# Norms in two column halves, a choice of experts from the logits, constant products of two widths, and a new order of the pieces

**Trace summary.** The page is one execution under the profiler, slowest core; times in us unless marked ns, Lnnn a source line. Parts: engine busy times, 40 slices in busy tenths (PEclk is TensorE's granted clock), DMA queues, the critical chain, the costliest instruction groups (busy, mean ns, idle before and its releaser), DMA issues.

```text
span 2806.8 us, 57509 instructions
## 1 busy us (share of the span) xinstructions
PE 2480.7 (88%) x23862; PEld 1651.5 (59%) x23862; DVE 1559.5 (56%) x3302; ACT 1222.0 (44%) x2086; POOL 461.5 (16%) x319
## 2 busy tenths in 40 slices
PE   4999799789999979977899988997899998898688
PEld 2574456676658445666565734567655663566657
DVE  3336857446543686733664377572465449665265
ACT  3345155363343525544434542554543452454442
POOL 0002511211000161121100034012200006202120
PEclk9998899998998889988999988998999999999998
DMA  6000000552000000056200000007510000003610
GB/s 238 2 2 1 1 9 8 178 161 78 18 2 1 1 1 9 8 145 188 83 18 1 1 1 5 6 10 219 163 41 11 2 1 1 1 3 95 198 50 9
DMA packets 79300, 137.90 MB, mean 49 GB/s; under 512 B 18112, under 2 KB 65344, under 8 KB 78144
## 3 DMA queue, kind: packets, MB, share of 16 engines
q1 hardware_dynamic: 74512, 121.56, 13.9%
q0 software_dynamic: 4384, 10.36, 1.2%
q10 hardware_dynamic: 144, 2.29, 0.2%
HBM read 118.05 MB, written 16.12 MB: 48 GB/s over the span
## 4 chain that ended last, share of the span: by engine, by line
PE 58%; DVE 15%; SPq 7%; issue 7%; ACT 6%; DMA 3%; POOL 2%; DVEq 0%; ACTq 0%
SPq L2783 4%; PE psum L232 3%; SPq L2784 3%; PE psum L238 3%; DVE tmp L2384 3%; PE psum L2505 3%; PE psum L534 2%; PE psum L3224 2%; PE psum L556 2%; PE psum L517 2%; PE psum L904 2%; DMA moe_weights<-expert_d 2%; PE psum L1494 2%; PE psum L567 2%; PE psum L1449 2%
## 5 line engine op out<-in xcount | busy, mean ns | idle before, releaser
L3224 PEld LDWEIGHTS psum<-consts 128*128 128x128 f32 x1876 | 254.8, 204 | 107.5 <-issue 105.6
L3224 PE MATMUL psum<-consts 128*128 128x128 f32 x1876 | 285.9, 295 | 0.0
L2505 PE MATMUL psum<-tmp,moe_weights 128*128 128x128 f32 x1440 | 191.0, 286 | 43.4 <-DMA moe_weights<-expert_d 40.7
L2505 PEld LDWEIGHTS psum<-tmp,moe_weights 128*128 128x128 f32 x1440 | 177.9, 200 | 55.0 <-issue 37.0
L2412 POOL TENSOR_TENSOR tmp<-tmp 128x1024 f32<-128x1024 f32 x64 | 182.3, 2857 | 140.2 <-DVE tmp L2384 140.2
L2384 DVE TENSOR_TENSOR_SCAN tmp<-tmp 128x1024 f32<-128x1024 f32 x64 | 174.5, 2732 | 0.8
L261 ACT ACTIVATE tmp<-psum 128x512 f32<-128x512 f32 x104 | 62.1, 597 | 219.1 <-PE psum L232 219.0
L203 ACT ACT_TABLE_LOAD x105 | 134.7, 1283 | 20.3 <-PEq L3277 18.5
L2537 PE MATMUL psum<-moe_weights,tmp 128*128 128x128 f32 x720 | 99.8, 291 | 43.8 <-DMA moe_weights<-expert_d 42.0
L1555 ACT COPY tmp<-psum 128x512 f32<-128x512 f32 x128 | 74.8, 586 | 110.6 <-PE psum L1481 110.1
L2537 PEld LDWEIGHTS psum<-moe_weights,tmp 128*128 128x128 f32 x720 | 91.4, 203 | 53.2 <-issue 48.2
(11 more groups left out here) (410 smaller groups left out, 5357.1 us busy)
## 6 DMA issues: line engine op xcount, KB each, us to landing
moe_weights<-expert_d SPq DMA_DIRECT2D x360, 192.0 KB, 2.7
moe_weights<-moe_d SPq DMA_DIRECT2D x4, 4120.0 KB, 12.7
results<-tmp SPq DMA_DIRECT2D x24, 256.0 KB, 3.1
tmp<-sorted SPq DMA_DIRECT2D x8, 512.0 KB, 4.5
tmp<-sorted SPq DMA_DIRECT2D x8, 448.0 KB, 5.6
weights<-weights_d SPq DMA_DIRECT2D x1, 2243.0 KB, 25.3
weights<-weights_d ACTq DMA_DIRECT2D x1, 2232.0 KB, 15.8
consts<-consts_d SPq DMA_DIRECT2D x1, 2102.5 KB, 15.7
```

Source lines behind the costliest of these rows:

```text
L2505: mm = eng.matmul(k.banks[s][:, at:at + 128], self.part(name, q, j, c), self.turned(self.EACH * q + j), start=True, stop=True)
L3224: eng.matmul(bank[:, 0:128], k.const("centre"), k.const("ident"), start=True, stop=True)
```

**Starting point.**

| | before |
|---|---|
| median of 3 runs | 2816.53 us (2789.32 to 2821.97) |
| profiled execution, its own time | 2808.64 us |
| its span in the trace | 2806.8 us |
| PE, matmuls | 2480.7 us busy, 88%, 23862 records |
| DVE | 1559.5 us busy, 56%, 3302 instructions |
| ACT | 1222.0 us busy, 44%, 2086 instructions |
| POOL | 461.5 us busy, 16% |
| mean granted TensorE clock | 0.936 |
| chain that ended last, by engine | PE 58%, DVE 15%, SP queue 7%, issue 7%, ACT 6%, DMA 3%, POOL 2% |

**Task.**

```python
def _layernorm(x, axis=-1, eps=1e-05):
    m = jnp.mean(x, axis=axis, keepdims=True)
    v = jnp.var(x, axis=axis, keepdims=True)
    return (x - m) / jnp.sqrt(v + eps)
...
    x = x + _L0_ffn_ref(_layernorm(x, axis=-1), ...)
    x = x + _L1_attn_ref(_layernorm(x, axis=-1), ...)
...
    # the gate of L2_ffn (L3_ffn adds a bias to the logits and keeps the two probabilities as they are)
    scores = jax.nn.softmax(xf @ gate_w.T, axis=-1)
    expert_weights, expert_indices = jax.lax.top_k(scores, K)          # K = 2
    expert_weights = expert_weights / jnp.sum(expert_weights, axis=-1, keepdims=True)
```

**Change tried.**

`HalfNorm` replaces `Norm` in nine classes of sublayers (two of them through `TwiceNorm`): the centring, the square, the mean and the logarithm are done for 256 columns at a time, each half in a PSUM bank of its own; the exponential and the product stay whole. The gate finds the first expert where the logit less its maximum is zero, the second from the exponentials that aren't divided by their sum, and computes the probabilities behind the choice, where they are needed at all. `WARM` gets a second width: its entries before are 938 products of 128 columns, and after 653 of 128 and 8 of 512 columns. `RUNS`, `WARM` and the `SPARE` strings are new throughout. One GpSimd operation becomes a multiplication and an addition with a negated constant.

```diff
+
+    PE, DVE, ACT = ("centre0", "centre", "var0", "var"), ("h",), ("sq0", "sq", "ln0", "ln", "rstd")
+    HALVES = ((0, slice(0, G // 2), "0"), (1, slice(G // 2, G), ""))
+
+    def centred(self, s):
+        return self.k.banks[s][:, G // 2:3 * G // 2]
+
+    def variance(self, s):
+        return self.k.banks[s][:, 5 * G // 2:7 * G // 2]
+
+    def pe(self, eng):
+        self.pe_centre(eng)
+        yield
+        yield from self.pe_var(eng)
+        yield
+
+    def pe_centre(self, eng):
+        k, u, s = self.k, self.sub, self.sub.s
+        u.input_ready(eng)
+        for _, cols, name in self.HALVES:
+            eng.matmul(self.centred(s)[:, cols], k.const("centre"), k.b(self.src, s)[:, cols], start=True, stop=True)\
+               .then_inc(u.pe.sem, u.pe.one("centre" + name))
+
+    def pe_var(self, eng):
+        k, u, s = self.k, self.sub, self.sub.s
+        for half, cols, name in self.HALVES:
+            if half:
+                yield
+            eng.wait_ge(u.act.sem, u.act.at("sq" + name))
+            eng.matmul(self.variance(s)[:, cols], k.const("mean"), k.b(self.rstd, s)[:, cols], start=True, stop=True)\
+               .then_inc(u.pe.sem, u.pe.one("var" + name))
+
+    def act(self, eng):
+        yield from self.act_squares(eng)
+        yield
+        yield from self.act_rstd(eng)
+        yield
+
+    def act_squares(self, eng):
+        k, u, s = self.k, self.sub, self.sub.s
+        for half, cols, name in self.HALVES:
+            if half:
+                yield
+            eng.wait_ge(u.pe.sem, u.pe.at("centre" + name))
+            eng.activation(k.b(self.rstd, s)[:, cols], self.centred(s)[:, cols], ACT.Square)\
+               .then_inc(u.act.sem, u.act.one("sq" + name))
+
+    def act_rstd(self, eng):
+        k, u, s = self.k, self.sub, self.sub.s
+        for _, cols, name in self.HALVES:
+            eng.wait_ge(u.pe.sem, u.pe.at("var" + name))
+            eng.activation(k.b(self.rstd, s)[:, cols], self.variance(s)[:, cols], ACT.Ln, **self.ln)\
+               .then_inc(u.act.sem, u.act.one("ln" + name))
+            yield
+        eng.wait_ge(u.act.sem, u.act.at("ln"))
+        eng.activation(k.b(self.rstd, s), k.b(self.rstd, s), ACT.Exp, scale=-0.5)\
+           .then_inc(u.act.sem, u.act.one("rstd"))
+
+
 class Sub:
 
 
...
-class TwiceNorm(Norm):
+class TwiceNorm(HalfNorm):
...
 class L0Xattn(Sub):
-    SPARE = "3333---1---333311--30---30---30330001-333333311--30---30---303"
+    SPARE = "333-3---1---333311--30---30---30330001-333333311--30---30---303"
...
     def pe_k(self, eng, p):
         if p == 0:
+            eng.wait_ge(u.act.sem, u.act.at("ln"))
             eng.wait_ge(u.gps.sem, u.gps.at("ctxa"))
...
 class Gate:
...
-        eng.activation(self.g(0), self.g(0), ACT.Exp).then_inc(u.act.sem, u.act.one("gexp"))
+        eng.activation(self.g(1), self.g(0), ACT.Exp).then_inc(u.act.sem, u.act.one("gexp"))
...
     def dve_logits(self, eng):
         k, u, s = self.k, self.sub, self.sub.s
+        logits = k.psum[s][3][:, 0:32].rearrange("p (t e) -> p t e", e=8)
         eng.wait_ge(u.pe.sem, u.pe.at("logit"))
         if self.bias:
-            ins = eng.tensor_tensor(self.t8(0), k.psum[s][3][:, 0:32].rearrange("p (t e) -> p t e", e=8),
-                                    k.weight(self.bias).unsqueeze(1).broadcast_to([128, NT, 8]), ALU.add)
-        else:
-            ins = eng.tensor_copy(self.g(0), k.psum[s][3][:, 0:32])
-        ins.then_inc(u.dve.sem, u.dve.one("glogit"))
-        yield
-        eng.wait_ge(u.dve.sem, u.dve.at("glogit"))
-        eng.tensor_reduce(self.sm(0), self.t8(0), AX.X, ALU.max).then_inc(u.dve.sem, u.dve.one("gmax"))
+            eng.tensor_tensor(self.t8(0), logits, k.weight(self.bias).unsqueeze(1).broadcast_to([128, NT, 8]), ALU.add)\
+               .then_inc(u.dve.sem, u.dve.one("glogit"))
+            yield
+            eng.wait_ge(u.dve.sem, u.dve.at("glogit"))
+            logits = self.t8(0)
+        eng.tensor_reduce(self.sm(0), logits, AX.X, ALU.max).then_inc(u.dve.sem, u.dve.one("gmax"))
         yield
         eng.wait_ge(u.dve.sem, u.dve.at("gmax"))
-        eng.tensor_tensor(self.t8(0), self.t8(0), self.over(0), ALU.subtract).then_inc(u.dve.sem, u.dve.one("gsub"))
+        eng.tensor_tensor(self.t8(0), logits, self.over(0), ALU.subtract).then_inc(u.dve.sem, u.dve.one("gsub"))
+
+    def dve_choice(self, eng):
+        u, g, t8 = self.sub, self.g, self.t8
+        rev = self.k.const("rev").unsqueeze(1).broadcast_to([128, NT, 8])
+        yield from self.dve_logits(eng)
+        yield
+        eng.wait_ge(u.dve.sem, u.dve.at("gsub"))
+        eng.scalar_tensor_tensor(t8(2), t8(0), 0.0, rev, ALU.is_equal, ALU.mult).then_inc(u.dve.sem, u.dve.one("gkey0"))
+        yield
+        eng.wait_ge(u.dve.sem, u.dve.at("gkey0"))
+        eng.tensor_reduce(self.sm(5), t8(2), AX.X, ALU.max).then_inc(u.dve.sem, u.dve.one("gmk0"))
+        yield
+        eng.wait_ge(u.dve.sem, u.dve.at("gmk0"))
+        eng.tensor_tensor(t8(3), t8(2), self.over(5), ALU.is_equal).then_inc(u.dve.sem, u.dve.one("gsel0"))
+        yield
+        eng.wait_ge(u.act.sem, u.act.at("gexp"))
+        eng.wait_ge(u.dve.sem, u.dve.at("gsel0"))
+        eng.scalar_tensor_tensor(g(4), g(3), -2.0, g(1), ALU.mult, ALU.add).then_inc(u.dve.sem, u.dve.one("grest"))
+        yield
+        eng.wait_ge(u.dve.sem, u.dve.at("grest"))
+        eng.tensor_reduce(self.sm(4), t8(4), AX.X, ALU.max).then_inc(u.dve.sem, u.dve.one("gm1"))
+        yield
+        eng.wait_ge(u.dve.sem, u.dve.at("gm1"))
+        eng.tensor_tensor(t8(5), t8(4), self.over(4), ALU.is_equal).then_inc(u.dve.sem, u.dve.one("ge1"))
+        yield
+        eng.wait_ge(u.dve.sem, u.dve.at("ge1"))
+        eng.tensor_tensor(t8(5), t8(5), rev, ALU.mult).then_inc(u.dve.sem, u.dve.one("gkey1"))
+        yield
+        eng.wait_ge(u.dve.sem, u.dve.at("gkey1"))
+        eng.tensor_reduce(self.sm(6), t8(5), AX.X, ALU.max).then_inc(u.dve.sem, u.dve.one("gmk1"))
+        yield
+        eng.wait_ge(u.dve.sem, u.dve.at("gmk1"))
+        eng.tensor_tensor(t8(6), t8(5), self.over(6), ALU.is_equal).then_inc(u.dve.sem, u.dve.one("gsel1"))
+        yield
+        eng.wait_ge(u.dve.sem, u.dve.at("gsel1"))
+        eng.tensor_tensor(g(7), g(3), g(6), ALU.add).then_inc(u.dve.sem, u.dve.one("gboth"))
+        yield
 
     def dve_probs(self, eng):
         u = self.sub
-        eng.wait_ge(u.act.sem, u.act.at("gexp"))
-        eng.tensor_reduce(self.sm(1), self.t8(0), AX.X, ALU.add).then_inc(u.dve.sem, u.dve.one("gsum"))
+        eng.tensor_reduce(self.sm(1), self.t8(1), AX.X, ALU.add).then_inc(u.dve.sem, u.dve.one("gsum"))
         yield
         eng.wait_ge(u.dve.sem, u.dve.at("gsum"))
         eng.reciprocal(self.sm(2), self.sm(1)).then_inc(u.dve.sem, u.dve.one("grecip"))
         yield
         eng.wait_ge(u.dve.sem, u.dve.at("grecip"))
-        eng.tensor_tensor(self.t8(1), self.t8(0), self.over(2), ALU.mult).then_inc(u.dve.sem, u.dve.one("gprob"))
-
-    def dve_best(self, eng, n):
-        u = self.sub
-        src, cand, sel = ((1, 2, 3), (4, 5, 6))[n]
-        rev = self.k.const("rev").unsqueeze(1).broadcast_to([128, NT, 8])
-        eng.wait_ge(u.dve.sem, u.dve.at("gprob" if n == 0 else "grest"))
-        eng.tensor_reduce(self.sm(3 + n), self.t8(src), AX.X, ALU.max).then_inc(u.dve.sem, u.dve.one(f"gm{n}"))
-        yield
-        eng.wait_ge(u.dve.sem, u.dve.at(f"gm{n}"))
-        eng.tensor_tensor(self.t8(cand), self.t8(src), self.over(3 + n), ALU.is_equal).then_inc(u.dve.sem, u.dve.one(f"ge{n}"))
-        yield
-        eng.wait_ge(u.dve.sem, u.dve.at(f"ge{n}"))
-        eng.tensor_tensor(self.t8(cand), self.t8(cand), rev, ALU.mult).then_inc(u.dve.sem, u.dve.one(f"gkey{n}"))
-        yield
-        eng.wait_ge(u.dve.sem, u.dve.at(f"gkey{n}"))
-        eng.tensor_reduce(self.sm(5 + n), self.t8(cand), AX.X, ALU.max).then_inc(u.dve.sem, u.dve.one(f"gmk{n}"))
-        yield
-        eng.wait_ge(u.dve.sem, u.dve.at(f"gmk{n}"))
-        eng.tensor_tensor(self.t8(sel), self.t8(cand), self.over(5 + n), ALU.is_equal).then_inc(u.dve.sem, u.dve.one(f"gsel{n}"))
-
-    def dve_rest(self, eng):
-        u, g = self.sub, self.g
-        eng.wait_ge(u.dve.sem, u.dve.at("gsel0"))
-        eng.scalar_tensor_tensor(g(4), g(3), -2.0, g(1), ALU.mult, ALU.add).then_inc(u.dve.sem, u.dve.one("grest"))
-
-    def dve_both(self, eng):
-        u, g = self.sub, self.g
-        eng.wait_ge(u.dve.sem, u.dve.at("gsel1"))
-        eng.tensor_tensor(g(7), g(3), g(6), ALU.add).then_inc(u.dve.sem, u.dve.one("gboth"))
-
-    def dve_gate(self, eng):
-        u, g = self.sub, self.g
-        self.dve_both(eng)
-        yield
-        eng.wait_ge(u.dve.sem, u.dve.at("gboth"))
-        eng.tensor_tensor(g(8), g(1), g(7), ALU.mult).then_inc(u.dve.sem, u.dve.one("gate"))
+        eng.tensor_tensor(self.t8(1), self.t8(1), self.over(2), ALU.mult).then_inc(u.dve.sem, u.dve.one("gprob"))
+        yield
 
 
...
         yield from self.norm.dve(eng)
         yield
```

(92 more changed lines are left out.)

124 lines of the change are left out of this document (58 added, 66 removed).

**Predicted.** Latency was taken as the bound: two streams share the engines, with dependent chains of norms and gates in PE's gaps. Norms 32, gates 12 and constant products 5 us sum to 49 off 2816.5: 2767 us, between 2695 and 2820.

**Outcome.** The edit cost 0.66% of the run time.

| | before | after |
|---|---|---|
| median of 20 runs | 2812.64 us (2783.81 to 2836.81) | 2820.06 us (2793.91 to 2845.25) |
| profiled execution, its own time | 2808.64 us | 2812.12 us |
| its span in the trace | 2806.8 us | 2810.3 us |
| mean granted TensorE clock, profiled execution | 0.936 | 0.926 |

The changed kernel is slower by 0.7%: ratio 1.0066, 95% interval 1.004 to 1.0093.

A forecast was written before the change was run, and what follows sets the result against it.

The forecast's parts named there:

- The norms: 72 norms of the sublayers: halves shorten each chain from 5.2 to about 4.3 us, 65 us in all, 32 counted.
- The gates: Choice of experts: up to six links of about 0.19 us and a 7.0 us wait drop, 28 us, 12 counted.
- the term for the new layout: PE's constant products: 285 fall away, net of eight wide ones, where gaps close; put at 5 us of gain.
- the strongest way to the other side: New order makes one stream wait, or fewer constant products lower the clock by two hundredths, giving back the gain: 2825 us.
- Both ways: One stream waits for the other through the new order; or the granted clock falls by two hundredths from 0.94.
- The constant products: Products of constants filling PE's gaps, 1876 records and 285.9 us; dropping 285 was put at 5 us of gain.

**Why the prediction was wrong.**

Forecast were 2767 us and a gain of 1.7%; the kernel became 0.7% slower. **The main cause is the new order of the pieces: with all new operations in the order of before the kernel took 2759.93 us against 2797.62 (ratio 0.9876), in the new order the ratio is 1.0066, and without any constant product the new order still stands 2.1% above the old one.**

**The norms: right.** The forecast had the chain of one norm shorter by 0.9 us and counted 32 us. An undisturbed norm went from 4.41 to 3.57 us, and the half norms alone, in the old order, gave a ratio of 0.9908 (0.9874 to 0.9941), some 26 us. That halves might cost PE more was tested and isn't so: two halves hold it for 1.13 us, one whole for 1.12. The mean duration of a record, 425 ns for 256 columns and 662 for 512, would have said otherwise. The Trainium skill, "Trainium Kernel Development and Optimization", section Performance Expectations, calls matmul busy time a bad metric for how close a kernel is to roofline, because matmuls are pipelined; these rows agree that they are, since four records of 425 ns fit into 1.13 us.

**The gates: about right.** Up to six links fewer were forecast, 1.4 us in sixteen gates and 0.7 in the eight of the last sublayer, of which 12 us were counted. The shortest chain from the gate's product to the choice went from 4.59 to 2.81 us in the sixteen and from 4.29 to 2.99 us in the eight; in the gates of the first and the last layer the probabilities now come behind the choice. With gate and GpSimd operation added to the half norms the ratio went from 0.9908 to 0.9876, some 9 us, though the two intervals overlap.

**The step that failed** is the term for the new layout in the sum. The forecast gave it 5 us of gain, for constant products "that go where gaps close", and put the order in which two streams' pieces go into each engine's queue at nothing; measured against the same operations in the old order, the new layout costs 1.9% (1.0066 / 0.9876), some 54 us. The order was named only as the strongest way to the other side, by which one stream waits for the other or the clock falls by two hundredths, to 2825 us. By its own figures that is 2821 (2480 us of PE from 0.94 to 0.92 are 54 us), above the end of the stated range, 2820. That the measured 2820.06 lies so close is in part luck, since the operations gave some 35 us and not 44, and the clock fell by 0.026 against the same operations in the old order. Both ways are seen in the traces; how much of the loss each makes is not shown:

- In the timed runs the granted clock is 0.924 on the mean in the new order and 0.950 with the same operations in the old one. In the two traces (2810.3 us at 0.926, 2764.6 us at 0.949) this is 416 us of half clock against 282 (twice the span times what is missing to 1). PE's work without constant products is 2222.8 us against 2156.3 (2447.1 less 224.3, 2439.5 less 283.2). The 66.5 us between them are about half of the 134 us more at half clock, as work at 1.2 in place of 2.4 GHz would have it. The products are 58.9 us fewer and PE's idle time 38.1 us more (363.2 against 325.1); busy and idle time add up to the span, so these three make up the 45.7 us between the spans. The kernel before took 2812.64 and 2797.62 us beside these two kernels, so up to a third of what lies between them may come from the chips and not from the order. In the two traces without any product, taken on one chip, the same holds: PE's work is 38.1 us more in the new order (2463.3 against 2425.2), about half of the 73 us more at half clock (2932.0 us at 0.845, 2883.3 us at 0.855), and its idle time is 10.6 us more.
- In turn 1 (the second; turns are counted from 0) the new order lets one stream run on at the other's cost, and at the point shown the first has gained nothing by it. The timeline of DVE in the changed kernel has the first stream's update behind the first attention of the next turn, and the second stream's behind its self-attention in the last layer of this one:

```profile
1408.79 0.69 DVE L487 TENSOR_TENSOR x<-tmp 128x512 f32<-128x512 f32 x1
1411.57 0.75 DVE L1696 SCALAR_TENSOR_TENSOR x<-psum,weights,x 128x512 f32<-128x512 f32 x1 [2.08 <-PE psum L1584]
```

With the same operations in the old order, the second stream's update, then the first's:

```profile
1380.20 0.75 DVE L1693 SCALAR_TENSOR_TENSOR x<-psum,weights,x 128x512 f32<-128x512 f32 x1
...
1408.88 0.69 DVE L483 TENSOR_TENSOR x<-tmp 128x512 f32<-128x512 f32 x1
```

The first stream is where it was (1408.79 and 1408.88 us), and the second comes 31 us later (1411.57 less 1380.20). In the same window, from the end of turn 1's experts to the end of turn 2's second layer, the new order loses 20.1 us (439.5 against 419.4). That the lag makes this loss is likely but not shown: the second stream's first update of the next turn comes only 10 us later than in the old order (1473.17 against 1462.91), the one behind it 39 us (1546.39 against 1507.19).

**The constant products** were thought of as filling only, and fewer of them as a gain of 5 us. In the kernel before, taking 285 of its 938 away cost 0.5% (ratio 1.0051, 1.0021 to 1.008), some 14 us, with the clock at 0.931 in place of 0.944. But more of them can't buy the loss of the order back: restored to 938 in the new order they brought the clock to 0.934, and the ratio was 1.0097 (1.0062 to 1.0132). Sixteen more a turn, put where the clock fell to 0.80 in the third layer's cross attentions, brought 1.00 there in three turns of four and 16 us over all turns; the experts' stage behind took 18 us more, and the ratio was 1.0054. The Trainium skill, "TensorE: Matmul & The Clock Gate", Part 1, section What's actually happening, says that the throttled state is the default and that activity releases it. The runs agree: with all new operations in the old order, the clock without any product is 0.856 in place of 0.950, and the kernel 4.3% slower (1.0304 / 0.9876).

What stays open: which lines of the new order draw the clock down and hold the second stream back, and which of the two comes first. The two orders as measured differ, besides the order, in the banks of the half means, in a piece of its own for each half and in two waits of TensorE for the logarithm. With whole norms, which lie in the banks of before and have no halves to split, the new order stood at 1.0135 (1.0069 to 1.0201), so banks and halves aren't the cause. The two waits weren't tried alone; in the changed kernel's trace PE's matmuls sit idle for them for 1.1 us in all and its weight loads for 2.9, far less than the 54 us.

**What to carry to other kernels.**

When a change comes with a new schedule, price the schedule by itself: put the new operations into the old order, with empty pieces where there are fewer, and the gain of the operations and the cost of the order come apart. Here a stretch at low clock, cured in one stage of two interleaved streams, gave 16 us there and cost 18 in the next, so judge such a cure by the whole time. A matmul's mean duration isn't what it costs the engine; read the time from the first to the last of a run of them (here four records of 425 ns on the mean took 1.13 us).

**What the runs showed of the hardware that wasn't expected.**

The GpSimd operation on 128 x 512 elements took 3.05 us as multiplication and subtraction, and 1.97 us in the changed kernel (1.73 in the old order) as multiplication and addition of the negated constant; with the half norms alone, and the subtraction kept, it stayed at 3.05. And within one kernel the time of single runs went with the granted clock: over the timed runs of the changed kernel, the slowest left out, the correlation of clock and time is -0.95, with 23 us less for each 0.01 more.
